# Four layers of mixtures and recurrences: repeated router columns, an fp32r output bias, a folded address matrix and separate load semaphores

**Trace summary.** How to read it: one execution, slowest core, us unless ns; L and a number is a source line. 1 busy time by engine, 2 the same in 40 slices (tenths; PEclk the granted TensorE clock), 3 DMA queues, 4 the chain that set the end, 5 groups by cost and what they waited for, 6 DMA issues and landing times.

```text
span 619.0 us, 12422 instructions
## 1 busy us (share of the span) xinstructions
PE 599.6 (97%) x4526; PEld 561.2 (91%) x4526; DVE 344.8 (56%) x1221; ACT 287.0 (46%) x955; POOL 110.6 (18%) x328
## 2 busy tenths in 40 slices
PE   8889999999999999999999999999999999999996
PEld 7678888889999999999999999999989889898995
DVE  4874655755455455355553554148947654775514
ACT  3365655646655455445564456646833323311210
POOL 3034111111111111111111110000211321222410
PEclk9999999999999999999999999999999999999999
DMA  8997000000000000000000000090201102002000
GB/s 261 376 287 126 2 1 2 2 2 1 2 2 1 1 2 2 2 2 1 2 1 1 2 2 2 1 199 7 104 2 59 50 5 103 6 5 104 10 1 9
DMA packets 47478, 26.99 MB, mean 44 GB/s; under 512 B 28425, under 2 KB 42681, under 8 KB 46905
## 3 DMA queue, kind: packets, MB, share of 16 engines
q1 hardware_dynamic: 45392, 25.71, 15.5%
q10 hardware_dynamic: 2024, 0.48, 0.4%
HBM read 25.61 MB, written 0.57 MB: 42 GB/s over the span
## 4 chain that ended last, share of the span: by engine, by line
PE 84%; DVE 10%; ACT 3%; issue 2%; POOL 0%; DVEq 0%; POOLq 0%
PE Y L1376 33%; PE U L1376 30%; PE HH L1376 8%; PE ZR L1376 7%; PE M L1376 5%; DVE acc_a L819 2%; ACT gated L653 1%; DVE acc_b L819 1%; DVE rh L819 1%; DVE rank L851 1%; DVE cmp_a L811 1%; DVE fresh L819 0%; ACT cand L631 0%; DVE cmp_b L811 0%; ACT scaled_hi L703 0%
## 5 line engine op out<-in xcount | busy, mean ns | idle before, releaser
L1376 PE MATMUL Y<-l_dn,gated 128*128 128x128 f32 x1152 | 162.7, 284 | 1.8 <-DVE acc_a L819 1.0
L1376 PEld LDWEIGHTS Y<-l_dn,gated 128*128 128x128 f32 x1152 | 141.1, 192 | 3.3 <-issue 2.0
L653 ACT ACTIVATE gated<-U,b1T 128x256 f32<-128x256 f32 x256 | 106.7, 473 | 0.0
L1376 PE MATMUL U<-l_x_hi,l_up_hi 128*128 128x256 f32 x256 | 82.8, 323 | 0.0
L635 ACT ACTIVATE h<-ZR,rnn_b 128x8 f32<-128x8 f32 x128 | 34.2, 267 | 90.0 <-PE ZR L1376 87.6
L819 DVE SCALAR_TENSOR_TENSOR fresh<-zr_s,cand 128x8 f32<-128x8 f32 x128 | 21.4, 167 | 94.4 <-ACT cand L631 92.0
L1376 PE MATMUL U<-l_x_hi,l_up_lo 128*128 128x256 f32 x256 | 72.1, 282 | 0.0
L1376 PE MATMUL U<-l_x_lo,l_up_hi 128*128 128x256 f32 x256 | 72.0, 281 | 0.0
L555 POOL TENSOR_SCALAR zh<-zr_s 128x8 f32<-128x8 f32 x128 | 25.7, 201 | 251.8 <-ACT zr_s L627 251.8
L631 ACT ACTIVATE cand<-HH 128x8 f32<-128x8 f32 x128 | 22.7, 177 | 96.5 <-PE HH L1376 96.5
L1376 PE MATMUL U<-scaled_hi,l_up_hi 128*128 128x256 f32 x192 | 57.7, 301 | 0.0
(11 more groups left out here) (263 smaller groups left out, 1199.0 us busy)
## 6 DMA issues: line engine op xcount, KB each, us to landing
l_bc<-dw SPq DMA_DIRECT2D x4, 1536.0 KB, 7.0
stage<-L_ffn_W_dram SPq DMA_DIRECT2D x4, 768.0 KB, 11.6
w_raw<-L_ffn_W_dram SPq DMA_DIRECT2D x12, 256.0 KB, 6.8
l_up_raw<-L_ffn_W_dram SPq DMA_DIRECT2D x1, 2048.0 KB, 9.8
l_up_raw<-L_ffn_w_dram SPq DMA_DIRECT2D x1, 2048.0 KB, 13.9
l0f_up<-L_ffn_w_dram SPq DMA_DIRECT2D x1, 768.0 KB, 6.8
l0f_dn<-L_ffn_w_dram SPq DMA_DIRECT2D x1, 768.0 KB, 8.7
x<-x_dram SPq DMA_DIRECT2D x1, 512.0 KB, 4.0
```

The costliest lines, as they stand in the source:

```text
L653: last = nc.scalar.activation(gated[:, n % 4, h * N:(h + 1) * N], U[n % 2][:, h * N:(h + 1) * N], ACT.Gelu, bias=b1T[:, col:col + 1])
L1376: return nc.tensor.matmul(out, lhsT, rhs, start=start, stop=stop, skip_group_check=shared)
```

**Starting point.**

| what | value |
|---|---|
| median of 3 runs | 621.6 us |
| profiled execution | 620.77 us, span 619.0 us |
| TensorE busy (PE) | 599.6 us, 97% |
| VectorE busy (DVE) | 344.8 us, 56% |
| ScalarE busy (ACT) | 287.0 us, 46% |
| GpSimd busy (POOL) | 110.6 us, 18% |
| share of PE in the chain that ended last | 84% |
| ACT l_up_hi waits for the DMA of l_dn | 1.5 us, once |
| POOL zh waits for ACT zr_s | 251.8 us, 128 times |

**Reference program.**

```python
# layer 0, conditioning: router over x and the condition, 8 experts, top 2
s = sigmoid(concat([xf, tf]) @ router_W)
h = gelu(einsum('nc,ech->enh', xf, W1e)); y = einsum('enh,ehc->enc', h, W2e)
# layer 1: GRU over T steps, then 8 experts of width 512, top 2
z = sigmoid(xzt + h @ U_z + vz); r = sigmoid(xrt + h @ U_r + vr)
hh = tanh(xht + r * h @ U + vh); h_new = (1.0 - z) * h + z * hh
all_out = einsum('bsef,efd->bsed', gelu(einsum('bsd,edf->bsef', x, W1) + b1), W2) + b2
# layer 2: the same kind of mixture
out = out + (hdn @ w2[e] + b2[e]) * comb[:, e:e + 1]
# layer 3: tanh recurrence over T steps, then three routers over 12 experts, top 3
x_addr = x_flat @ P_w.T                      # 64 values
dw1, dw2, dw3 = (route(x_addr @ U.T) for U in (U1, U2, U3))
h = gelu(apply_mixture(x_flat, dw1, W1)); y = apply_mixture(h, dw2, W2) + dw3 @ b2
```

**Change tried.** The first group of router products is given 128 columns each, the 8 weight columns repeated 16 times, of which only the first 8 of each are kept by the next one; these products come before the wait for the condition. Layer loads have a semaphore for each tensor. The output bias of layers 1 and 2 is held as rounded part and rest in three groups of rows, the weights likewise in three groups of columns, so that one fp32r product gives the bias; GpSimd prepares the rows in GRU steps 12 to 19, VectorE splits the weights of each chunk. P_w and the routers' vectors are multiplied once at the start, and layer 3 uses that product alone.

```diff
 
-L3_ADDR, L3_SCORE, L3_DW, W2_SLOT = [C3 + CT // 2 + i for i in (0, 1, 9, 6)]
+L3_SCORE, L3_DW, W2_SLOT = [C3 + CT // 2 + i for i in (0, 8, 6)]
 POOL_FIRST = [0, 1, 2, 4]
 W2_LATE = 6
+B2_STEP = 12
 L3_WIDE = 8
...
         l0_rw = sb("l0_rw", [P, 2, E])
-        b2 = [sb(f"l{l}_b2", [P, D]) for l in (1, 2)]
+        b2 = [sb(f"l{l}_b2", [P, D], F32R) for l in (1, 2)]
         gate_w = sb("gate_w", [P, 2, E])
...
         R12 = [score, sig_a, sig_b, rank, mask, gap, top, den]
-        combT_a = sb("combT_a", [P, N])
-        combT_b = sb("combT_b", [P, N])
+        combT_a = sb("combT_a", [P, N], F32R)
+        combT_b = sb("combT_b", [P, N], F32R)
+        mix_parts = sb("mix_parts", [P, TILES, 32], F32R)
         pair_w = sb("pair_w", [P, 4 * D], F32R)
...
         ld_w13, ld_bias, third_ready = sem("ld_w13"), sem("ld_bias"), sem("third_ready")
-        ld_l1, ld_l2, ld_w1, ld_w2 = sem("ld_l1"), sem("ld_l2"), sem("ld_w1"), [sem(f"ld_w2_{third}") for third in range(E3 // 4)]
+        ld_up, ld_dn = (sem("ld_l1_up"), sem("ld_l2_up")), (sem("ld_l1_dn"), sem("ld_l2_dn"))
+        ld_w1, ld_w2 = sem("ld_w1"), [sem(f"ld_w2_{third}") for third in range(E3 // 4)]
         u_full = sem("u_full")
...
 
-        W13_LOADS, L0_LOADS, L0F_LOADS, L12_LOADS, W1_LOADS, W2_LOADS = 2, 3, 2, 2, 4, 4
+        W13_LOADS, L0_LOADS, L0F_LOADS, W1_LOADS, W2_LOADS = 2, 3, 2, 4, 4
         first_loads = [
...
         ]
-        bias_loads = [(b2[l][at(32 * b, E), :], a[f"L{l + 1}_ffn_b2"]) for l in range(2) for b in range(P // 32)]
+        def b2_raw(l, part, parts=1):
+
+            return l3_up_turned[:, l, part * D:(part + parts) * D]
+
+        bias_loads = [(b2_raw(l, part // 2)[at(32 * b + part * E, E), :], a[f"L{l + 1}_ffn_b2"])
+                      for l in range(2) for b in range(P // 32) for part in range(3)]
         bias_loads += [(l3_b2[at(32 * b, E3), :], a["L3_ffn_b2"]) for b in range(P // 32)]
...
                 sp.dma_start(dst, src).then_inc(ld_small, 16)
-            sp.dma_start(l1_up_raw[:, :, :], a["L1_ffn_W1"].rearrange("e d f -> d e f")).then_inc(ld_l1, 16)
-            sp.wait_ge(zeros, 4)
+            sp.dma_start(l1_up_raw[:, :, :], a["L1_ffn_W1"].rearrange("e d f -> d e f")).then_inc(ld_up[0], 16)
+            sp.wait_ge(zeros, 5)
             for dst, src in late_loads:
                 sp.dma_start(dst, src).then_inc(ld_late, 16)
-            sp.dma_start(l1_dn[:, :, :, :], a["L1_ffn_W2"].rearrange("e (q p) d -> p e q d", p=P)).then_inc(ld_l1, 16)
-            sp.dma_start(l2_up_raw[:, :, :], a["L2_ffn_w1"].rearrange("e d f -> d e f")).then_inc(ld_l2, 16)
-            sp.dma_start(l2_dn[:, :, :, :], a["L2_ffn_w2"].rearrange("e (q p) d -> p e q d", p=P)).then_inc(ld_l2, 16)
+            sp.dma_start(l1_dn[:, :, :, :], a["L1_ffn_W2"].rearrange("e (q p) d -> p e q d", p=P)).then_inc(ld_dn[0], 16)
+            sp.dma_start(l2_up_raw[:, :, :], a["L2_ffn_w1"].rearrange("e d f -> d e f")).then_inc(ld_up[1], 16)
+            sp.dma_start(l2_dn[:, :, :, :], a["L2_ffn_w2"].rearrange("e (q p) d -> p e q d", p=P)).then_inc(ld_dn[1], 16)
             for b in range(W1_LOADS):
...
                                base=0, pattern=[[-1, P]], channel_multiplier=1).then_inc(ident_made, 1)
-            for t in (cond_pair, b2[0], b2[1], l3_b2):
-                pool.memset(t[:, :], 0.0).then_inc(zeros, 1)
+            for t in (cond_pair[:, :], b2_raw(0, 0, 2), b2_raw(1, 0, 2), l3_b2[:, :]):
+                pool.memset(t, 0.0).then_inc(zeros, 1)
+            pool.memset(mix_parts[:, :, :].bitcast(F32), 0.0).then_inc(zeros, 1)
             own(pool.memset(rank_mask[:, :], 1.0 / (D * R)))
...
             pool.wait_ge(m_free, m_of("mid", 1) + 1)
-            pool.wait_ge(zeros, 5)
+            pool.wait_ge(zeros, 6)
             own(nc.gpsimd.tensor_tensor(out=pair_bias[:, 3 * D:], in0=pair_bias[:, 3 * D:], in1=cond_pair[:, :], op=ALU.add))
...
 
+            def b2_part(l, part):
+
+                if (l, part) == (0, 0):
+                    pool.wait_ge(ld_bias, 16 * len(bias_loads))
+                rounded = [b2_raw(l, 2 + side).bitcast(F32R) for side in range(2)]
+                if part < 2:
+                    own(nc.gpsimd.tensor_copy(rounded[part], b2_raw(l, part)))
+                if part == 2:
+                    own(nc.gpsimd.tensor_tensor(out=b2_raw(l, 1), in0=b2_raw(l, 1), in1=rounded[1].bitcast(F32), op=ALU.subtract))
+                if part == 3:
+                    nc.gpsimd.tensor_tensor(out=b2[l][:, :], in0=rounded[0].bitcast(F32), in1=b2_raw(l, 1), op=ALU.add).then_inc(b2_ready, 1)
+
             for step in range(T):
                 gru_keep_of(step)
+                if B2_STEP <= step < B2_STEP + 8:
+                    b2_part((step - B2_STEP) // 4, (step - B2_STEP) % 4)
 
...
                     nc.scalar.activation(b1T[:, :], m[:, 0:2 * E * Q], ACT.Copy)
-                    nc.scalar.activation(l3_pT[:, :], m[:, 128:128 + DA], ACT.Copy)
                     nc.scalar.activation(l3_uT[:, :], m[0:DA, 256:256 + NR3 * E3], ACT.Copy).then_inc(m_free, 1)
+                if n == MID_SLOT + 5:
+                    sc.wait_ge(m_full, m_of("mid", 3) + 1)
+                    sc.wait_ge(m_free, m_of("mid", 3))
+                    nc.scalar.activation(l3_sT[:, :], bank_of("mid", 3)[:, 0:NR3 * E3], ACT.Copy).then_inc(m_free, 1)
 
...
                     if e == 0:
-                        sc.wait_ge((ld_l1, ld_l2)[l], 16 * L12_LOADS)
+                        sc.wait_ge(ld_up[l], 16)
                         if l == 1:
...
                         dve.wait_ge(ld_w1, 16 * W1_LOADS)
+                        dve.wait_ge(b2_ready, 2)
                     v.transpose(l3_up_turned[:, e, :].rearrange("p (q b f) -> p b q f", q=Q, f=32),
...
 
+            def split_weights(l, k):
+
+                dve.wait_ge(comb_ready, routed(l, k))
+                mix = mix_l[l][:, :, 0:E]
+                parts = mix_parts[:, :, :].rearrange("p i (s e) -> p i s e", e=E)
+                if (l, k) == (0, 0):
+                    dve.wait_ge(zeros, 5)
+                own(v.tensor_copy(parts[:, :, 0:3:2, :], mix.unsqueeze(2).to_broadcast([P, TILES, 2, E])))
+                own(tt(parts[:, :, 1, :], mix, parts[:, :, 0, :], ALU.subtract))
+
             def turn_weights(weights, turned, on_groups):
 
-                own(v.transpose(turned[:, :, :].rearrange("p i t -> p (i t)"), weights[:, :, :].rearrange("p i t -> p (i t)")))
+                own(v.transpose(turned[:, :, :].rearrange("p i t -> p (i t)"), weights.rearrange("p i t -> p (i t)")))
                 return tt(on_groups[:, :].rearrange("p (i b t) -> p i b t", i=TILES, t=32),
...
                         if back == 5:
-                            turn_weights(mix_l[l], comb_turned, (combT_a, combT_b)[l]).then_inc(combT_ready, 1)
+                            split_weights(l, k)
+                            turn_weights(mix_parts[:, :, :].bitcast(F32), comb_turned, (combT_a, combT_b)[l]).then_inc(combT_ready, 1)
 
...
                 mm(M[0][:, 64:64 + E], l0f_rw_in[:, :], ident[0:E, 0:E]).then_inc(m_full, 1)
+                pe.wait_ge(x_rest, 2)
+                rows_again = [l0_rw[:, half, :].unsqueeze(1).to_broadcast([P, P // E, E]) for half in range(2)]
+
+
+                for i in range(T * B // P):
+                    mm(M[1][:, at(i * E, P)], xT[:, i * P:(i + 1) * P], rows_again[0])
                 pe.wait_ge(set_up, 1)
-                pe.wait_ge(x_rest, 2)
-                for i in range(T * B // P):
-                    mm(M[1][:, i * E:(i + 1) * E], xT[:, i * P:(i + 1) * P], l0_rw[:, 0, :])
-                last = mm(M[1][:, T * B // P * E:(T * B // P + 1) * E], cond_tok[:, :], l0_rw[:, 1, :])
+                last = mm(M[1][:, at(T * B // P * E, P)], cond_tok[:, :], rows_again[1])
                 last.then_inc(m_full, 1)
...
                 mm(m[:, 0:2 * E * Q], b1_in[:, :], ident[0:2 * E * Q, 0:2 * E * Q])
-                mm(m[:, 128:128 + DA], l3_p_in[:, :], ident[0:DA, 0:DA])
                 mm(m[0:DA, 256:256 + NR3 * E3], l3_u_in[:, :], ident[0:NR3 * E3, 0:NR3 * E3]).then_inc(m_full, 1)
 
+
+            def score_set_up():
+                pe.wait_ge(m_free, m_of("mid", 2) + 1)
+                m = bank("mid", 3)
+                mm(m[:, 0:NR3 * E3], l3_p_in[:, :], l3_uT[:, :]).then_inc(m_full, 1)
 
...
                     if (e, k) == (0, 0):
-                        pe.wait_ge((ld_l1, ld_l2)[stream == "B"], 16 * L12_LOADS)
+                        pe.wait_ge(ld_dn[stream == "B"], 16)
                 for q in range(Q):
...
                 pe.wait_ge(combT_ready, 2 * k + l + 1)
+                if k == 0:
+                    pe.wait_ge(b2_ready, l + 1)
                 if (l, k) == (0, 0):
...
 
-            def l3_address(c, idx, bank):
+            def l3_scores(c, idx, bank):
                 pe.wait_ge(l3_ready, 2 * c + 1)
                 wait_m(idx)
-                mm(bank[0:DA, 0:N], l3_pT[:, :], l3_in).then_inc(m_full, 1)
-
```

(44 more changed lines are left out.)

**Effect.** New time over old: 0.9881, so faster.

The changed kernel takes 614.27 us (median of 5 runs, 613.80 to 614.91) against 621.6 us (median of 5 runs, 620.53 to 624.32): a ratio of 0.9881 with a 95% interval of 0.9861 to 0.9902. By that ratio it is 7.4 us less, between 6.1 and 8.6. The span of the profiled execution fell from 619.0 to 611.9 us, 7.1 us. Some executions of the kernels here, the one before too, take 12 to 19 us longer, with a lower granted clock in some of the GRU steps of the two that were profiled; they are left out of the comparisons, and of their profiles only stretches at full clock are used where times are compared.

The account below looks back on a forecast made before the run. TensorE, busy for 599.6 of 619.0 us, was taken to bound the kernel. Terms 2.0 + 2.4 + 1.7 + 0.3 - 0.3 - 0.3 = 5.8 us gave 615.8 us, between 613.6 and 618.3.

Parts of the forecast that it names:

- 1.7 us for the fold: Layer 3 address product: eight instructions go, four fp32 products of 0.43 us each, saving 1.7 us.
- 2.3 us for the start: Ahead of the GRU: 2.0 us from the router products and 0.3 us from separate load semaphores.
- 1.8 us net for the bias product: Output bias as fp32r: 2.4 us saved, less 0.3 us for filled waits and 0.3 us for added VectorE work.
- held the scores equal: Layer 3 scores: they stay at their count of instructions, so no gain was counted.
- 0.3 us for each of eight products: Bias products: fp32r makes two instructions one, an estimated 0.3 us saved by each of eight, 2.4 us.
- 0.3 us back where a product fills a wait: Bias products: one or two fill a wait for the last sums and give 0.3 us back.
- 0.3 us back for the added work on VectorE: Before each turning of the weights: two small VectorE operations can delay a recurrent step, about 0.3 us in all.
- fall into its waits: GRU steps: GpSimd's eight roundings fall into its waits, 251.8 us over 128 steps.
- 2.0 us from the router part: Start: about 1.3 us from faster projections, 0.5 us of the wait, a guessed 0.2 us of slow products behind.
- 0.3 us from the load semaphores: Start: ScalarE's 1.5 us wait for an unread down weight ends; perhaps 0.3 us of that reaches TensorE.
- The clock: Projections behind the router: narrow 8-column products seem to drop the clock from 2.4 to 1.2 GHz; 128 columns should hold it.
- What was said to turn it round: Clock falls anyway or elsewhere; over ten recurrent steps lose 0.4 us each, giving 623 us; chance of slower 0.03.

**Why the prediction held, and where its terms were off.**

The prediction said that TensorE bounds the kernel, so that what leaves its stream shortens the run by about its own time, and it added up 5.8 us. It forecast 615.8 us, between 613.6 and 618.3, and 614.27 us was measured. That mechanism is what happened: TensorE, 97% busy, is busy for 7.0 us less and the span is 7.1 us shorter. The main cause is the folded address matrix. Alone it shortened the stretches that hold the address products by 4.32 us (157.49 to 153.17 us). The start gave 2.0 us and the bias product 1.1 us net; 0.3 us was lost in the GRU stretch: 4.3 + 2.0 + 1.1 - 0.3 = 7.1 us. By the same terms the prediction had 1.7 us for the fold, 2.3 us for the start and 1.8 us net for the bias product. One was 2.6 us too small and the others 0.3 and 0.7 us too large, so that the sum came near is in part luck.

**The address product was mis-sized, 1.7 us for 4.3 us.** The prediction counted four fp32 products of 0.43 us and held the scores equal. But in the kernel before, each address product ran on 64 columns of the array and each group of scores on 64 rows, and between full-array products such a group cost 0.76 us. With nothing removed and the same products on full shapes (128 columns, 128 rows) the address product cost 0.43 us there and the scores 0.45 us, and the stretches named above fell by 2.06 us (157.49 to 155.43 us). So of the fold's 4.3 us nearly half is the shape; the products themselves are 4 x 0.43 = 1.7 us, and 0.5 us no run here divides further. The Trainium skill states this in TensorEngine Tiling (Array Packing), section Key Properties: "Changing tiling mode (not just tile) drains the TensorE". The trace agrees in that a partial shape cost 0.2 to 0.3 us for each pair of changes, there and back; the draining itself isn't visible in it.

**The bias product was over-sized, 1.8 us net for 1.1 us.** The prediction had 0.3 us for each of eight products, 0.3 us back where a product fills a wait, and 0.3 us back for the added work on VectorE. The size of the step was right: where nothing interferes, each sum is 0.3 us shorter. But of eight, two stood ahead of a wait for VectorE's last sum, which simply grew (from nothing to 0.28 us for the first of them); for the last, TensorE's timeline before and after:

```profile
454.09 0.71 PE L1376 MATMUL M<-ident,acc_b 128*128 128x128 f32 x4 [0.46 <-DVE acc_b L819]
```

```profile
450.20 0.71 PE L1410 MATMUL M<-ident,acc_b 128*128 128x128 f32 x4 [0.78 <-DVE acc_b L846]
```

That is 0.6 us given back, not 0.3. The added work is not free either. Against the changed kernel with the bias part taken out, the eight GRU steps in which GpSimd rounds the bias take 0.32 us more (17.33 us in both traces with the bias part, 17.00 to 17.02 us in five without), and TensorE's product on `rh` is 0.4 us later at the first chunk's split of the weights, where VectorE has two operations of 0.18 and 0.17 us more to do just ahead of it. Another 0.18 us is lost at two of the first GRU steps, long before the roundings; the kernel with full shapes and no bias part loses the same there, so this isn't the bias part's. Six sums at 0.31 us less these three are 0.95 us; the traces with and without the bias part say 1.11 us. That GpSimd's roundings "fall into its waits" was true for GpSimd and wrong for the chain: they held VectorE up (next section but one).

**The start gave 2.0 us for 2.3 us, by another split.** The prediction had 2.0 us from the router part and 0.3 us from the load semaphores; it was 2.0 us for both, and 0.2 us of that was there before the first changed product (single executions differ by up to 0.9 us there, 9.11 to 10.01 us). The clock was read rightly, as far as it is shown: with 8-column products ahead the granted clock was 0.56 (1.2 GHz for most of the stretch), also when the wait ahead of them was taken away, and 1.00 with products of 128 columns. In each trace with 8-column products TensorE also waited 0.5 to 0.6 us just ahead of them or behind, so their columns alone aren't isolated; waits as long at other places, between 28 and 31 us, left the clock at 1.00. The eight projections fell from 3.39 to 1.95 us. The Trainium skill, in TensorE: Matmul & The Clock Gate, Part 1, has the clock follow activity: "the default state is throttled, and activity releases the throttle". The trace shows the two levels, but not what counts as activity: before the change TensorE was busy for all of the 1.60 us from 10.90 to 12.50 us, on its 8-column products, and from 13.00 to 13.50 us the granted clock was 0.50.

With the router part alone only 0.97 us reached the GRU's start, since ScalarE ran into the load of a down weight that it doesn't read and waited 3.74 us instead of 1.5. A semaphore of its own for that load removes the wait. Between the traces with the router part alone and with all but the bias part the GRU's start moved by 1.2 us, so the semaphores are worth about 1 us once the router part is there, where this load lands as late as in that trace; they weren't tried alone. What counts is not the length of ScalarE's wait but when it ends, and whether TensorE is at its projection by then:

| kernel | ScalarE's wait for l_dn, us | ends at, us | TensorE idle behind it, us | GRU's input product on x, us |
|---|---|---|---|---|
| before, with full array shapes | 0.7 | 29.07 | 0.12 | 53.20 |
| before | 1.5 | 29.71 | 0.12 | 53.05 |
| before, with the router part | 3.7 | 30.28 | 1.33 | 52.08 |
| before, with the order of the router products alone | 2.8 | 30.52 | 0.40 | 52.59 |
| before, with the address part | 4.7 | 32.44 | 2.17 | 54.13 |
| before, with the bias and address parts | 4.7 | 33.08 | 2.19 | 56.49 |
| whole change without the bias part | none | - | 0.12 | 50.84 |
| whole change | none | - | 0.12 | 51.03 |

"TensorE idle" is its wait ahead of `U<-l_in,l0f_up` at about 32 us. In the kernel before, the 1.5 us wait cost TensorE nothing there: its own wait is the same 0.12 us as without it.

**The product that prepares the fold cost nothing that the traces show.** It was no term of the sum, rightly. It runs ahead of the GRU, where TensorE waits for VectorE anyway, and the wait behind it shrinks. Before, and after:

```profile
38.22 1.13 PE L1376 MATMUL Y<-l0f_dn,gated 128*128 128x128 f32 x8 [0.91 <-DVE acc_a L819]
```

```profile
34.37 0.41 PE L1410 MATMUL M<-l_uT,l_p_in 64*128 64x36 f32 x2
34.70 1.13 PE L1410 MATMUL U<-l_in,l0f_up 128*128 128x256 f32 x4
36.21 1.13 PE L1410 MATMUL Y<-l0f_dn,gated 128*128 128x128 f32 x8 [0.38 <-DVE acc_a L846]
```

The 0.3 us lost in the GRU stretch (352.04 us with everything but the bias part, 351.70 us before) lies behind it. Half of it, 0.16 us, is lost at two GRU steps (the 23rd and 24th: 2.60 and 2.10 us for 2.53 and 2.01) in each of the four kernels with the folded matrix, with and without the bias part. It isn't there in the kernel before, with the order alone or with full shapes; why is open.

**What was said to turn it round didn't.** The prediction feared that the clock falls elsewhere and that recurrent steps lose 0.4 us each at more than ten places. One step lost 0.4 us, the one at the first split. The granted clock is 1.00 in each stretch of the changed kernel up to 555 us and 0.98 in the last 57 us, as before.

**What to carry to other kernels.**

In a stream of full-array products, price a small product by the distance between its full-array neighbours' starts, not by its own duration, and look at the rows and columns of the array that it takes: one on 64 rows or columns cost 0.2 to 0.3 us more here than the same work padded to 128. Where one engine's early gain meets a shared load semaphore the gain can stop there, so give each transfer that has another first reader a semaphore of its own before counting a gain ahead of it. A stretch at half clock was repaired here by widening the products ahead of it, and that cost next to nothing: 16 instructions took 1.95 us with 8 columns and 2.05 us with 128. Work put on an idle engine is free only if it doesn't slow the engine beside it: time the chain's own operations next to it.

**What the hardware showed that was not expected.**

A small VectorE operation of the GRU slows down while GpSimd runs an operation on two inputs. The GRU's `fresh` takes 0.17 us, and 0.23 to 0.33 us where it meets one of the four two-input operations of the bias part. Next to the part's one-input roundings it stays at 0.17 us. The timeline of the changed kernel, VectorE and GpSimd, and the same step without the bias part:

```profile
85.69 0.46 POOL L576 TENSOR_TENSOR l_up_turned<-l_up_turned 128x128 f32<-128x128 f32 x1
85.85 0.32 DVE L846 SCALAR_TENSOR_TENSOR fresh<-zr_s,cand 128x8 f32<-128x8 f32 x1 [0.74 <-ACT cand L658]
```

```profile
85.43 0.17 DVE L824 SCALAR_TENSOR_TENSOR fresh<-zr_s,cand 128x8 f32<-128x8 f32 x1 [0.71 <-ACT cand L636]
```

The Trainium skill's GPSIMD Engine Reference, section Specifications, has the two engines share their SBUF interfaces, with contention where VectorE's instruction has two SBUF inputs; `fresh` has two, and the trace agrees with up to 0.16 us. The eight steps with this work take 0.32 us more than without the bias part; no run here moved the roundings alone out of the GRU steps.
